# Transposes of the second activation in another PSUM bank, weight scaling in three parts, weight moves spread out

## What was changed

Three places change. In the front, the scaling of a weight piece is cut into three parts, which follow the first, second and third remainder of the group instead of standing ahead of the first. In the last quad, the 14 moves have slots of their own from step 24 on (4 slots a step) in place of two a step from step 31; moves 0 to 3, 4 to 7 and 8 to 13 wait for 2, 4 and 6 rounded pieces, only the last six wait for the gates, and the magnitudes lie in another order so that an early move writes over none still wanted. In the FFN, the two last transposes of the hidden activation come first and go to the first half of bank 0, whose second half takes the transposes of the first activation; they no longer wait for the gate's activation, and the first activation's transposes wait until ScalarE has copied them out.

```diff
--- before.py
+++ after.py
@@ -396,16 +396,21 @@
                 dve.scalar_tensor_tensor(out=rest[:, m, :], in0=banks[:, 2 + m, :], scalar=bqk[:, m, b:b + 1],
                                          in1=parts[:, u, m, 0, :], op0=ALU.add, op1=ALU.subtract).then_inc(rest_ok, 1)
 
-            def weight_scale(i):
+            scale_links = [Chain(dve, scale_own, 3 * i) for i in range(6)]
+
+            def weight_scale(i, m):
 
                 weights, scale, inv = weight_piece(kept, i)
-                links = Chain(dve, scale_own, 3 * i)
-                dve.wait_ge(raw_in, 48)
-                links(dve.tensor_reduce(inv, blocks16(weights), AX.X, ALU.max, apply_absolute_value=True))
-                links(dve.tensor_scalar(scale, inv, GROW / 6.0, 1e-12 * GROW, ALU.mult, ALU.max))
-                links(dve.reciprocal(inv, scale))
-                dve.tensor_tensor(blocks16(weights), blocks16(weights), widen16(inv), ALU.mult)\
-                   .then_inc(kept["normed"], 1)
+                links = scale_links[i]
+                if m == 0:
+                    dve.wait_ge(raw_in, 48)
+                    links(dve.tensor_reduce(inv, blocks16(weights), AX.X, ALU.max, apply_absolute_value=True))
+                if m == 1:
+                    links(dve.tensor_scalar(scale, inv, GROW / 6.0, 1e-12 * GROW, ALU.mult, ALU.max))
+                    links(dve.reciprocal(inv, scale))
+                if m == 2:
+                    dve.tensor_tensor(blocks16(weights), blocks16(weights), widen16(inv), ALU.mult)\
+                       .then_inc(kept["normed"], 1)
 
             def take_v(n):
 
@@ -450,11 +455,11 @@
                     normalise(n + 1)
                 if n + 2 < N:
                     take_moments(n + 2)
-                if n >= 2:
-                    weight_scale(n - 2)
                 for what, m in ORDER:
                     if what == "first":
                         first_rest(n, m)
+                        if n >= 2:
+                            weight_scale(n - 2, m)
                 if n == 1:
                     fold(1)
                 take_v(n)
@@ -590,7 +595,10 @@
 BIG_QUADS, BIG_AT = (4, 5, 6), {13: 0, 29: 1}
 ROUND_AT = {20: 0, 21: 1, 23: 2, 24: 3, 26: 4, 27: 5}
 GATE_AT, FOLD_AT = {29: 0, 30: 3}, 32
-MOVE_FROM, MOVES = 31, 2 * 2 * CT + 3 * CT
+MOVES = 2 * 2 * CT + 3 * CT
+MOVE_AT = [96, 99, 102, 105, 112, 115, 118, 121, 132, 135, 138, 141, 144, 147]
+MOVE_NEEDS = {0: 2, 2 * CT: 4, 4 * CT: 6}
+MAG_PLACE = [3, 4, 5, 0, 1, 2]
 AHEAD = [u for u in range(NU) if UNITS[u][0] < 2 or (UNITS[u][0] == 2 and UNITS[u][1] < 3)]
 BEHIND = [u for u in range(NU) if u not in AHEAD]
 HALF = 20
@@ -644,7 +652,7 @@
         if closes(u):
             wanted.append((place + TURN_AFTER, ("max", (ahead, UNITS[u][0]))))
     if kind == "last":
-        wanted += [(MOVE_FROM * SLOTS + 2 * i, ("move", i)) for i in range(MOVES)]
+        wanted += [(MOVE_AT[i], ("move", i)) for i in range(MOVES)]
     for place, event in sorted(wanted):
         events[min(place, NS * SLOTS - 1)].append(event)
     return [events[s * SLOTS:(s + 1) * SLOTS] for s in range(NS)]
@@ -967,8 +975,8 @@
                             pe.transpose(banks[:, bank, :].bitcast(BF16)[0:48, 0:P],
                                          neg3[:].rearrange("p a b -> p (a b)"), identb[:]).then_inc(neg_turned, 1)
                         else:
-                            if which == 0:
-                                pe.wait_ge(quantised, 6)
+                            if which in MOVE_NEEDS:
+                                pe.wait_ge(quantised, MOVE_NEEDS[which])
                             for part, at, w in moves[which][1]:
                                 tr = pe.transpose(banks[0:moves[which][0], bank, at:at + w], part, identf[0:w, 0:w])
                             tr.then_inc(wt_mm, 1)
@@ -1008,7 +1016,7 @@
                     else:
                         rows, _, width, copies = moves[which]
                         dve.wait_ge(wt_mm, which + 1)
-                        if which == 0:
+                        if which == 4 * CT:
                             dve.wait_ge(gates_ok, 2)
                         for dst, gate in copies:
                             turned = banks[0:rows, bank, 0:width]
@@ -1036,12 +1044,12 @@
                     act.wait_ge(kept["parts_out"][u], 16 * 2 * CT * NG)
                     act.wait_ge(kept["v_out"][u], 16 * NG)
             act.wait_ge(kept["normed"], i + 1)
-            act.activation(magnitude[0:weights.shape[0], i, 0:weights.shape[1]], weights, ACT.Abs, scale=UP * BELOW)\
+            act.activation(magnitude[0:weights.shape[0], MAG_PLACE[i], 0:weights.shape[1]], weights, ACT.Abs, scale=UP * BELOW)\
                .then_inc(magic, 1)
 
         def weight_round(dve, i):
             weights, scale, inv = weight_piece(kept, i)
-            big = magnitude[0:weights.shape[0], i, 0:weights.shape[1]]
+            big = magnitude[0:weights.shape[0], MAG_PLACE[i], 0:weights.shape[1]]
             dve.wait_ge(magic, i + 1)
             links = Chain(dve, round_own, 2 * i)
             links(dve.scalar_tensor_tensor(out=weights, in0=big, scalar=FLOOR, in1=weights, op0=ALU.max, op1=ALU.subtract))
@@ -1376,7 +1384,7 @@
                     n, b = late
                     dve.wait_ge(silu_ok, n + 1)
                     dve.wait_ge(up_mm, n + 1)
-                    need(dve, h2Tb_mm, n - 1)
+                    need(dve, h2Ta_mm, n - 1)
                     dve.tensor_tensor(act_in[:, b, 0:I].rearrange("p (a n) -> p a n", a=2),
                                       gate[:, b, :].rearrange("p (a n) -> p a n", a=2),
                                       banks[:, 4:6, 0:HI], ALU.mult).then_inc(h_ok, 1)
@@ -1406,12 +1414,13 @@
                        .then_inc(silu_ok, 1)
                 if (t := tile(s, par, 6)):
                     n, b = t
+                    act.wait_ge(h2Tb_mm, n + 1)
+                    need(act, down_mm, n)
+                    act.activation(h2T[:, 4:NK, :], banks[:, 0, 0:2 * P].rearrange("p (k n) -> p k n", n=P), ACT.Copy)\
+                       .then_inc(h2Tb_ok, 1)
                     act.wait_ge(h2Ta_mm, n + 1)
-                    need(act, down_mm, n)
                     act.activation(h2T[:, 0:4, :], banks[:, 6, :].rearrange("p (k n) -> p k n", n=P), ACT.Copy)\
                        .then_inc(h2Ta_ok, 1)
-                    act.wait_ge(h2Tb_mm, n + 1)
-                    act.activation(h2T[:, 4:NK, :], banks[:, 2:4, HI:HI + P], ACT.Copy).then_inc(h2Tb_ok, 1)
                 if (t := tile(s, par, 2)):
                     n, b = t
                     act.wait_ge(q1["normed"], n + 1)
@@ -1442,16 +1451,14 @@
                 if (t := tile(s, par, 6)):
                     n, b = t
                     pe.wait_ge(q2["quantised"], n + 1)
+                    need(pe, h2Tb_ok, n)
+                    for k in range(4, NK):
+                        tr = pe.transpose(banks[:, 0, (k - 4) * P:(k - 3) * P], act_in[:, b, k * P:(k + 1) * P], identf[:])
+                    tr.then_inc(h2Tb_mm, 1)
                     need(pe, h2Ta_ok, n)
                     for k in range(4):
                         tr = pe.transpose(banks[:, 6, k * P:(k + 1) * P], act_in[:, b, k * P:(k + 1) * P], identf[:])
                     tr.then_inc(h2Ta_mm, 1)
-
-                    need(pe, silu_ok, min(s - 3, NTILE) if isinstance(s, int) else s - 3)
-                    need(pe, h2Tb_ok, n)
-                    for k in range(4, NK):
-                        tr = pe.transpose(banks[:, k - 2, HI:HI + P], act_in[:, b, k * P:(k + 1) * P], identf[:])
-                    tr.then_inc(h2Tb_mm, 1)
                 if (t := tile(s, par, 1)):
                     n, b = t
                     pe.wait_ge(y_in[b], 16 * turn(n, b))
@@ -1464,6 +1471,8 @@
                     n, b = t
                     pe.wait_ge(q1["quantised"], n + 1)
                     need(pe, hqT_ok, n)
+                    if (old := tile(s, par, 6)):
+                        pe.wait_ge(h2Tb_ok, old[0] + 1)
 
                     for k in range(CT):
                         tr = pe.transpose(banks[:, 0, C + k * P:C + (k + 1) * P], hn[:, b, k * P:(k + 1) * P], identf[:])
```

## What the kernel has to compute

```python
def fp4_linear(x, w):                 # both sides quantised in blocks of 16 along k
    return jnp.einsum('bsk,nk->bsn', fp4_quant_dequant(x), fp4_quant_dequant(w))

mod = (_silu(L0_c) @ L0_wmod).reshape(2, 6, 1, -1)
sa, ca, ga, sb, cb, gb = (mod[:, i] for i in range(6))
ga = (2 * (ga >= 0) - 1) * jnp.maximum(jnp.abs(ga), 0.25)
gb = (2 * (gb >= 0) - 1) * jnp.maximum(jnp.abs(gb), 0.25)
h = _layernorm(x) * (1 + ca) + sa
x = x + ga * attention(h, w_attn, b_attn, w_proj, b_proj)
h = _layernorm(x) * (1 + cb) + sb
hidden = silu(fp4_linear(h, w_gate)) * fp4_linear(h, w_up)      # 704 columns
x = x + gb * fp4_linear(hidden, w_down)
```

## The kernel as it stood

| | before |
|---|---|
| median of 3 runs | 1299.08 us (1295.45 to 1300.69) |
| the profiled execution: own time, span | 1301.35 us, 1299.6 us |
| TensorE matmul busy | 1207.4 us, 93% of the span |
| VectorE busy | 1160.7 us, 89% |
| ScalarE busy | 707.3 us, 54% |
| GpSimd busy | 341.8 us, 26% |
| granted TensorE clock, mean | 0.981 |

### Profiler output for the unedited kernel

The page is one execution under the profiler, slowest core; times in us unless marked ns, Lnnn a source line. Parts: engine busy times, 40 slices in busy tenths (PEclk is TensorE's granted clock), DMA queues, the critical chain, the costliest instruction groups (busy, mean ns, idle before and its releaser), DMA issues. The chain is left out here.

```text
span 1299.6 us, 42671 instructions
## 1 busy us (share of the span) xinstructions
PE 1207.4 (93%) x18622; PEld 742.2 (57%) x18622; DVE 1160.7 (89%) x2187; ACT 707.3 (54%) x949; POOL 341.8 (26%) x403
## 2 busy tenths in 40 slices
PE   7888889999999999999999999999867999999997
PEld 4554346556556555555555655555435667767675
DVE  5777989999999999999999999999948999999995
ACT  2334047767677767677767776777742233232232
POOL 3445011021021021121121121111223554454442
PEclk9989889999999999999999999999988999999999
DMA  6669624025025026025025024101101111111100
GB/s 181 215 188 169 180 45 72 14 55 90 14 56 92 9 53 95 12 53 93 14 53 92 16 52 84 24 12 21 31 19 30 49 41 45 37 41 45 37 29 21
DMA packets 94360, 80.57 MB, mean 62 GB/s; under 512 B 37594, under 2 KB 82780, under 8 KB 94174
## 3 DMA queue, kind: packets, MB, share of 16 engines
q1 hardware_dynamic: 91002, 74.70, 25.5%
q10 hardware_dynamic: 3172, 3.15, 0.8%
HBM read 51.72 MB, written 26.08 MB: 60 GB/s over the span
## 5 line engine op out<-in xcount | busy, mean ns | idle before, releaser
L990 DVE TENSOR_REDUCE part_max<-banks 128x1 f32<-128x512 f32 (+3 forms) x1120 | 697.3, 669 | 45.4 <-PE banks L925 23.7
L1091 ACT ACTIVATE probs<-banks 128x1024 f32<-128x1024 f32 (+3 forms) x640 | 542.0, 895 | 245.8 <-PE banks L949 244.9
L920 PE MATMUL banks<-k_in,q_in 96*32 96x512 bf16 (+3 forms) x5120 | 442.2, 352 | 22.4 <-DVE part_max L990 19.8
L949 PE MATMUL banks<-q_in,k_in 99*32 99x512 bf16 (+3 forms) x5120 | 348.0, 349 | 2.2 <-DMA q_in<-neg_rows_dram 1.4
L902 PE MATMUL banks<-probs,v_in 128*32 128x256 f32 (+2 forms) x4608 | 338.3, 369 | 8.3 <-POOL probs L1135 7.7
L920 PEld LDWEIGHTS banks<-k_in,q_in 96*32 96x32 bf16 x5120 | 146.6, 95 | 143.9 <-DVE part_max L990 60.3
L1135 POOL TENSOR_SCALAR_AFFINE_SELECT probs<-probs 128x512 f32<-128x512 f32 x128 | 83.8, 655 | 407.1 <-ACT probs L1091 407.1
L949 PEld LDWEIGHTS banks<-q_in,k_in 99*32 99x32 bf16 x5120 | 135.4, 97 | 94.5 <-ACT probs L1091 9.3
L902 PEld LDWEIGHTS banks<-probs,v_in 128*32 128x32 f32 x4608 | 133.5, 110 | 90.7 <-POOL probs L1135 14.6
L1439 PE MATMUL banks<-spare,hqT 128*128 128x352 f32 x512 | 159.0, 464 | 4.7 <-ACT hqT L1424 4.7
L1439 PEld LDWEIGHTS banks<-spare,hqT 128*128 128x128 f32 x512 | 98.1, 192 | 55.4 <-ACT hqT L1424 5.6
(11 more groups left out here) (123 smaller groups left out, 1025.9 us busy)
## 6 DMA issues: line engine op xcount, KB each, us to landing
q_in<-q_parts SPq DMA_DIRECT2D x48, 192.0 KB, 4.6
k_in<-k_parts SPq DMA_DIRECT2D x48, 192.0 KB, 5.0
q_parts<-spare SPq DMA_DIRECT2D x16, 384.0 KB, 3.8
k_parts<-spare SPq DMA_DIRECT2D x16, 384.0 KB, 5.5
v_rows<-spare SPq DMA_DIRECT2D x8, 512.0 KB, 6.6
v_stage<-v_rows SPq DMA_DIRECT2D x8, 512.0 KB, 4.3
inv_rep<-inverse_sums SPq DMA_DIRECT2D x128, 32.0 KB, 2.1
y_cols<-o_sb SPq DMA_DIRECT2D x128, 32.0 KB, 1.7
```

Of the source, the lines that this page charges most:

```text
L920: mm = pe.matmul(banks[c:c + STRIP, bank, at:at + keys], q_in[0:KR, first + i, q0 + c:q0 + c + STRIP], k_in[0:KR, first + i, j * GT:j * GT ...
L949: mm = pe.matmul(sT[c:c + STRIP, h, lo:GT], k_in[:, buf * QUAD + h, kt * P + c:kt * P + c + STRIP], q_in[:, buf * QUAD + h, qb * GT + lo:( ...
L990: dve.reduce_max(part_max[:, qb % 2, h0:h0 + nh, t, j:j + 1], banks[:, bank, 0:nh * keys].rearrange("p (h k) -> p h k", h=nh), AX.X).then_ ...
L1091: act.activation(probs[:, s % 2, 2 * p:2 * p + 2, lo:GT], sT[:, 2 * p:2 * p + 2, lo:GT], ACT.Exp)\
```

## Expected

The prediction took TensorE and ScalarE to bound the last quad, VectorE and partly transfers the front, VectorE the FFN. Its terms summed as 1299 - 5 (moves) - 6 (front) - 0 (FFN) = 1288 us, range 1279 to 1296.

## On the chip

The kernel needs nearly the same time, 0.49% less.

The changed kernel took 1292.30 us (median of 7 runs, 1290.68 to 1293.43) against 1299.65 us for the kernel before on the same chip: 7.35 us less, ratio 0.9951 with a 95% interval of 0.9936 to 0.9967 (the two medians by themselves give 0.9943). The profiled execution took 1292.42 us, its span was 1290.7 us.

The account below looks back on a forecast made before the run.

Parts of the forecast that it names:

- faster by over 0.5%: Whole kernel: the case that the changed kernel takes over 0.5% less time than before, chance 0.74.
- within 0.5%: Whole kernel: the case that the time stays within 0.5% of the kernel before, chance 0.18.
- the front's term of 6 us: Front: weight-scaling pieces fill VectorE's waits, up to 11 us in six groups, partly held back by transfers; counted -6 us.
- busy transfers: Front: transfers nine tenths busy or more in the span's fourth fortieth, so attention's first loads hold back part of 11 us.
- The moves' term of 5 us: Last quad of attention: earlier weight moves with fewer waits recover most of 6 us lost at the gates; counted -5 us.
- some short waits: Last quad: short waits come back where a round sits ahead of a copy; no separate size given.
- The FFN's term of nothing: FFN: VectorE sets the 9.66 us step, TensorE's 0.39 us wait is off that path; counted 0.
- The rival, that the FFN step follows TensorE: FFN: new wait costs 0.6 us in 32 tiles, 19 us, giving 1307 us; slower by over 0.5% had 0.08.

## Review

### Why the prediction was right in direction and too large in size

The time went down, as forecast, and by less: 1292.3 us where 1288 was the likeliest case, inside the range of 1279 to 1296. Of the chances, "faster by over 0.5%" had 0.74 and "within 0.5%" 0.18. The measured change lies on that border: 0.49% by the ratio of the runs, 0.57% by the two medians, with an interval of 0.33 to 0.64%, so which of the two cases came stays open.

- **Main cause.** Two parts of the change carry the 7.35 us, each by about half. In the front, pieces of weight scaling fill time in which VectorE had waited: with the weight scaling in three parts alone the kernel took 1295.4 us, 4.0 us less than before, and attention's first score product started 4.5 us earlier (120.51 instead of 125.02 us). In the last quad, the wait behind the gates, 7.06 us of idle ScalarE, is gone: with the new slots and waits of the weight moves alone the kernel took 1294.7 us, 4.6 us less. The transposes of the FFN alone took 1298.7 us against 1299.3, which is no difference (ratio 0.9988 to 1.0007). The sum of the three, 9.2 us, and the 7.35 us of the whole are no contradiction: the intervals are 1.2 to 2 us wide on either side.

- **The step that failed: the front's term of 6 us, which measured 4.0 (2.2 to 4.8).** The prediction let the pieces of scaling fill VectorE's waits of 0.61 and 1.26 us in each of six groups, 11 us in all, and held back about half of that for busy transfers. The first two pieces do fit. The third, the product with the reciprocal scales, doesn't: it takes 1.95 us in its new place instead of 1.22, ahead of the fourth remainder, so that ScalarE waits 1.90 us for that remainder, and ScalarE issues the next load of x only behind it. That load starts the next group, so the delay is paid again in each. With these three parts VectorE was through with the front 6.5 us earlier than before; with the product behind the fourth remainder and nothing else changed it was 11.6 us earlier, and the kernel gained 9.7 us instead of 4.0.

- **The transfers held less than the prediction said.** In the trace with the front part alone SyncE was still issuing a store of v, queued behind attention's first loads, 1.85 us after VectorE's last copy of v (120.01 against 118.16 us), and the first score product started 0.5 us behind that. So the transfers held about 2 us there and the product's place cost VectorE about 5 (11.6 less 6.5; in these is one load of x that took 6.25 us up to VectorE's first step instead of 4.68 in the group before), where the prediction had put all of the shortfall down to the transfers. With the product behind the fourth remainder that hold was gone too, so the 5.8 us between the two gains are the product's place with all that followed from it.

- **Why the product takes longer there.** In the trace with the front part alone it starts at 54.36 us, while GpSimd's subtraction (54.08 to 55.24) is open, and ends 1.08 us behind that; the subtraction that GpSimd starts next takes 2.15 us instead of 1.16. Both read two tensors in SBUF. The Trainium skill, "SBUF — State Buffer", section "Who interferes with whom", says that a VectorE instruction with two SBUF inputs and a GpSimd instruction that reads SBUF need the same port, that the first one holds it for its whole length, and that the other waits. By that rule the product would stand for 0.88 us and then take its 1.22, 2.10 us in all, and the subtraction 1.13 + 1.16 = 2.29; the trace agrees to 0.14 us, with 1.96 and 2.15. With the product behind the fourth remainder less of it overlaps, 0.22 us with the subtraction ahead of it, and it took 1.30 us. In the kernel before, the same product overlapped a GpSimd memset, which reads nothing in SBUF, and took 1.22 us. That the wait is the port's was read from these rows; no run took GpSimd's work away. The product's place costs more than the port: its whole 1.95 us stand ahead of the fourth remainder, and only 0.73 of them are the wait.

- **The moves' term of 5 us was sized rightly (4.6), in part by luck.** The prediction took the loss from a single trace and allowed for "some short waits" that come back. Both were too small. The waits that came back are long: the first move at step 24 finds the second weight piece not yet rounded, TensorE waits 2.73 us, ScalarE 5.14 us, and from there TensorE runs at 1.2 GHz for most of 918 to 930 us (granted 0.57 there, 1.00 in the kernel before). And the loss that went away was larger in three other traces of the old moves than in that one, as the last point says. With the first moves at steps 28 and 29 and the rest spread behind them, so that TensorE has no wait for VectorE's rounding or its copies in the whole quad, the kernel took 1288.4 us, about 4 us less than the changed kernel, and its last quad 92.7 us instead of 95.7. How much of this is the wait and how much the half clock behind it stays open, as both went down together; that the clock has a part shows in two traces with the same moves and the same wait, whose last quads took 95.73 us at a mean granted clock of 0.95 and 94.36 us at 0.96. One reading of a row was off without touching the sum: the move that waits 4.09 us is the fourth, not the third, with three moves already in the ring of three banks.

- **The FFN's term of nothing was right.** VectorE works nearly back to back, and the step is 9.67 us with and without the new transposes. TensorE's lost wait of 0.39 us per step bought nothing: the same matmuls count as busy for 244.5 instead of 238.5 us of the 250 from 1000 to 1250 us, and the step stays VectorE's. The rival, that the FFN step follows TensorE and gets 0.6 us longer, fell with it: TensorE waits for the new copy five times in the whole FFN, 2.8 us in all.

- **A reading of mine that the runs corrected.** From the two first traces the last quad gained only 2.4 us (98.10 to 95.73). Three more traces with the old moves showed 100.4 to 100.6 us for it. The clock goes with the difference: the granted clock over the whole quad is 0.97 in the first trace and 0.93 in the three others, which have a second, shorter stretch at 1.2 GHz some 56 us into the quad and a longer one at the moves. A stretch of one trace varies by more than 2 us between executions of the same code, and the timed runs decide.

### What to carry to other kernels

Work that is cut up to fill an engine's waits should go behind the last instruction that another engine waits for, unless the pieces together are no longer than the waits behind them. Two pieces of together 1.94 us cost nothing here, for 1.87 us of waits: the fourth remainder started 4.0 us behind the first, as before. A third piece in the wrong place gave back 5.8 of 9.7 us, because it delayed the load that starts the next group. When a long wait is broken up by starting work earlier, look at what the earliest piece waits for: the wait moved from 4.09 us at step 32 to 2.73 us at step 24, and slots that suit the producer's pace got 4 us more. An engine's lost wait is worth nothing in a stage that another engine fills without gaps.

### What the runs showed of the hardware

A VectorE product and a GpSimd subtraction, each with two SBUF inputs, did not share time in proportion where they overlapped. The recorded times are, to 0.14 us, those of the later one standing still until the other is through, and both show the wait as busy time (1.96 us for a product of 1.22, 2.15 us for a subtraction of 1.16). VectorE's gate operation, 0.69 us, took 1.65 us beside GpSimd's products, and that is part of the wait of 4.09 us from which the change set out.

TensorE's granted clock fell to 1.2 GHz at waits of 2.7 and 4.1 us for VectorE in the last quad. A shorter dip came also behind 8 us of diagonal steps in which TensorE had worked 4.6 us: 0.57 granted over the next 4 us in three traces with the old moves, 0.60 with the moves from step 28 on. In the trace of the kernel before, with the same steps, it didn't come at all (1.00).

With the DMA engines fully busy, issuing a transfer took long itself: on SyncE two stores of k parts took 6.17 us to issue (108.33 to 114.50), where each load issued just ahead of them took 0.43 us.
